# Blocks of 256 KB at the opening, statistics of two token tiles interleaved, and two 8-byte-per-partition reads from ScalarE's queue, in a decoder half on 8 cores

### What is the reference?

```python
def layernorm(x):
    return (x - mean(x)) / sqrt(var(x) + 1e-5)

def attention(x, w_qkv, w_o):                    # 16 heads of 128, 512 tokens, width 512
    qkv = einsum('bsh,hf->bsf', x, w_qkv)        # q, k, v: b h s d
    scores = einsum('bhqd,bhkd->bhqk', q, k) / sqrt(128)
    probs = softmax(scores, axis=-1)
    values = einsum('bhqk,bhkd->bhkd', probs, v) # column sums of probs times v
    return einsum('bsf,fh->bsh', values, w_o)

x = x + attention(layernorm(x), w_qkv, w_o)
x = x + cross_attention(layernorm(x), ctx, mask) # 64 memory tokens
x = x + router_and_ffn(layernorm(x), ...)        # W plus a rank-16 delta of the top 2 of 16 experts
```

### What does the change do?

The host packs the first head's weights as Q, K and V blocks of 256 KB each. SyncE loads tile 0, tile 1, Q weights, tile 2, tile 3, K weights, V weights, each by a transfer of 256 KB on a semaphore of its own. ScalarE issues two extra reads, of the first two floats of each partition row of the Q weights and of token tile 2, into a scratch tile that nothing reads. VectorE takes the statistics of tiles 2 and 3 between the low splits of tiles 0 and 1, and gives both variances in one instruction, and GpSimd takes both roots in one. VectorE, not GpSimd, makes the low part of the K weights. ScalarE takes the high part of Q ahead of that of tile 0. TensorE runs the three Q parts of own tokens first, then K and V parts, then turns tiles 2 and 3.

```diff
+        touched = sb("touched", [P, 2, 2])
...
             load_tokens(0)
             load_tokens(1)
-            sp.dma_start(w_raw[:, 0, Q:V].rearrange("p c n -> p (c n)"),
-                         A_wqk_first.rearrange("p c k d -> p (c k d)")).then_inc(w_first_loaded[Q], 16)
-
-            sp.dma_start(x_rows[:, NTO:NT].rearrange("p t d -> p (t d)"),
-                         A_x[OWN:SQ, :].rearrange("(p t) d -> p (t d)", t=NT - NTO)).then_inc(x_loaded[NTO], 16)
-            sp.dma_start(w_raw[:, 0, V], A_wv_first.rearrange("p k d -> p (k d)")).then_inc(w_first_loaded[V], 16)
+            load_first_weights(Q)
+            load_tokens(2)
+            load_tokens(3)
+            load_first_weights(K)
+            load_first_weights(V)
             load_weights(1)
...
+            sp.wait_ge(first_touched, 16 * 2)
             sp.wait_ge(stored, 16 * len(Y_PIECES))
...
-            first_root(0)
-            first_root(1)
+            pool.wait_ge(xn_ready, NTO)
             w_low(0, Q)
-            w_low(0, K)
-            first_root(2)
-            first_root(3)
-
-            pool.wait_ge(xn_ready, NT)
+            pool.wait_ge(var_ready, NTO + 1)
+            inverse_roots(rstd[:, NTO:NT], var_eps[:, NTO:NT], rstd_ready)
+
+            pool.wait_ge(w_split, 2)
             w_low(0, V)
...
             first_part(Q, q_own_ps[:, 0:OWN], own, HI, HI, True, False)
+            pe.wait_ge(w_split, Q + 1)
+            first_part(Q, q_own_ps[:, 0:OWN], own, LO, HI, False, False)
+            pe.wait_ge(x_split, NTO)
+            first_part(Q, q_own_ps[:, 0:OWN], own, HI, LO, False, True).then_inc(q_own_proj, 1)
             pe.wait_ge(w_hi, K + 1)
             first_part(K, k_ps[:, own], own, HI, HI, True, False)
-            pe.wait_ge(x_split, NTO)
-            first_part(Q, q_own_ps[:, 0:OWN], own, HI, LO, False, False)
             first_part(K, k_ps[:, own], own, HI, LO, False, False)
-            pe.wait_ge(w_split, Q + 1)
-            first_part(Q, q_own_ps[:, 0:OWN], own, LO, HI, False, True).then_inc(q_own_proj, 1)
-            pe.wait_ge(w_split, K + 1)
-            first_part(K, k_ps[:, own], own, LO, HI, False, True)
-            first_turn(2)
             pe.wait_ge(w_hi, V + 1)
             first_part(V, v_ps, own, HI, HI, True, False)
             first_part(V, v_ps, own, HI, LO, False, False)
+            first_turn(2)
             first_turn(3)
+            pe.wait_ge(w_split, K + 1)
+            first_part(K, k_ps[:, own], own, LO, HI, False, True)
             pe.wait_ge(x_hi, NT)
             first_part(K, k_ps[:, rest], rest, HI, HI, True, False)
+            first_part(K, k_ps[:, rest], rest, LO, HI, False, False)
             pe.wait_ge(w_split, V + 1)
             first_part(V, v_ps, own, LO, HI, False, True).then_inc(v_proj, 1)
-            first_part(K, k_ps[:, rest], rest, LO, HI, False, False)
...
+            for i, src in enumerate((A_w_first[Q].rearrange("p k d -> p (k d)"), A_x[OWN:OWN + P, :])):
+                act.dma_start(touched[:, i], src[:, 0:2]).then_inc(first_touched, 16)
...
+            w_high(0, Q)
             x_high(0)
-            w_high(0, Q)
             x_high(1)
...
-            first_statistics(0)
-            first_statistics(1)
-            first_norm(0)
-            first_norm(1)
+            for t in range(NTO):
+                stats = first_statistics(t)
+                aggregate = first_aggregate(t, stats)
+                first_variance(slice(t, t + 1), aggregate)
+            for t in range(NTO):
+                first_norm(t)
             x_low(0)
+            stats = [first_statistics(2)]
             x_low(1)
-            first_statistics(2)
-            first_statistics(3)
+            stats.append(first_statistics(3))
+            aggregates = [first_aggregate(t, stats[t - NTO]) for t in range(NTO, NT)]
+            first_variance(slice(NTO, NT), aggregates[-1])
             first_norm(2)
             first_norm(3)
+            dve.wait_ge(w_hi, K + 1)
+
+            dve.wait_ge(w_split, 1)
+            nc.vector.tensor_tensor(w_sp[:, 0, LO, K], w_raw[:, 0, K], w_sp[:, 0, HI, K].bitcast(fp32), ALU.subtract)\
+                .then_inc(w_split, 1)
```

More of the change, by code:

```diff
@@ L10, with decoder_half @@
 P = 128
-def decoder_half(nc, A_x, A_wqk_first, A_wv_first, A_wqkv, A_wo, A_WT, A_xaw, A_BT, A_rw2T, A_mem, A_memT, A_mask, A_bias, A_rb1,
+def decoder_half(nc, A_x, A_w_first, A_wqkv, A_wo, A_WT, A_xaw, A_BT, A_rw2T, A_mem, A_memT, A_mask, A_bias, A_rb1,
                  A_rb2, A_gates, out):
@@ L164, in decoder_half @@
         eT_ps = [score_ps[2], q_ps]
-        x_loaded = [sem(f"x_loaded{t}") for t in range(NT - 1)]
-        w_first_loaded = {Q: sem("w_first_qk_loaded"), V: sem("w_first_v_loaded")}
+        x_loaded = [sem(f"x_loaded{t}") for t in range(NT)]
+        w_first_loaded = [sem(f"w_first_loaded{c}") for c in range(3)]
         w_loaded = [sem(f"w_loaded{i}") for i in range(2)]
         wo_loaded = [sem(f"wo_loaded{i}") for i in range(2)]
+        first_touched = sem("first_touched")
         W_loaded = sem("W_loaded")
@@ L268, in wait_weights @@
             if h == 0:
-                eng.wait_ge(w_first_loaded[V if c == V else Q], 16)
+                eng.wait_ge(w_first_loaded[c], 16)
             else:
@@ L294, in load_out_weights, with load_first_weights @@
                 sp.dma_start(wo_raw[:, h % 2], A_wo[h]).then_inc(wo_loaded[h % 2], 16)
+            def load_first_weights(c):
+                sp.dma_start(w_raw[:, 0, c], A_w_first[c].rearrange("p k d -> p (k d)")).then_inc(w_first_loaded[c], 16)
             load_tokens(0)
             load_tokens(1)
-            sp.dma_start(w_raw[:, 0, Q:V].rearrange("p c n -> p (c n)"),
-                         A_wqk_first.rearrange("p c k d -> p (c k d)")).then_inc(w_first_loaded[Q], 16)
-            sp.dma_start(x_rows[:, NTO:NT].rearrange("p t d -> p (t d)"),
-                         A_x[OWN:SQ, :].rearrange("(p t) d -> p (t d)", t=NT - NTO)).then_inc(x_loaded[NTO], 16)
-            sp.dma_start(w_raw[:, 0, V], A_wv_first.rearrange("p k d -> p (k d)")).then_inc(w_first_loaded[V], 16)
+            load_first_weights(Q)
[3 more added lines that the diff above has]
+            load_first_weights(V)
             load_weights(1)
@@ L386, in _ @@
             link(nc.gpsimd.memset(minus_half[:, :], -0.5))
-            def first_root(t):
+            for t in range(NTO):
                 pool.wait_ge(var_ready, t + 1)
                 inverse_roots(rstd[:, t:t + 1], var_eps[:, t:t + 1], rstd_ready)
-            first_root(0)
-            first_root(1)
+            pool.wait_ge(xn_ready, NTO)
             w_low(0, Q)
-            w_low(0, K)
-            first_root(2)
-            first_root(3)
-            pool.wait_ge(xn_ready, NT)
+            pool.wait_ge(var_ready, NTO + 1)
+            inverse_roots(rstd[:, NTO:NT], var_eps[:, NTO:NT], rstd_ready)
+            pool.wait_ge(w_split, 2)
             w_low(0, V)
@@ L419, in _ @@
                     low(lo, raw, hi).then_inc(ffn_split, 1)
-            pool.wait_ge(var_ready, NT + 1)
+            pool.wait_ge(var_ready, NTO + 2)
             inverse_roots(mem_scale[:, :], var_eps[:, 0:NTO], rstd_ready)
-            pool.wait_ge(var_ready, NT + 2)
+            pool.wait_ge(var_ready, NTO + 3)
             inverse_roots(rstd[:, 0:NTO], var_eps[:, 0:NTO], rstd_ready)
@@ L647, in _ @@
                 factor(hidden_ps, hidden, k, LO, HI, False, False)
-            pe.wait_ge(rstd_ready, NT + 2)
+            pe.wait_ge(rstd_ready, NTO + 3)
             for t in range(NTO):
@@ L854, in first_statistics, with first_aggregate, first_variance @@
             def first_statistics(t):
[L855 to L858, removed]
+                dve.wait_ge(x_loaded[t], 16)
+                return mark(nc.vector.bn_stats(bn[:, t], x_rows[:, t]))
+            def first_aggregate(t, stats):
+                join(stats)
+                return mark(nc.vector.bn_aggr(mv[:, t], bn[:, t]))
+            def first_variance(of, aggregate):
+                join(aggregate)
+                nc.vector.tensor_scalar(var_eps[:, of], mv[:, of, 1], EPS, None, ALU.add).then_inc(var_ready, 1)
             def first_norm(t):
-                dve.wait_ge(rstd_ready, t + 1)
+                dve.wait_ge(rstd_ready, min(t, NTO) + 1)
                 nc.vector.tensor_scalar(norm_buf[:, t], x_rows[:, t], mv[:, t, 0:1], rstd[:, t:t + 1],
@@ L1032, in _ @@
                 link(nc.vector.tensor_reduce(mem_max[:, t:t + 1], ms_ps[t][:, 0:M], AX.X, ALU.max, negate=True))
-                dve.wait_ge(rstd_ready, NT + 1)
+                dve.wait_ge(rstd_ready, NTO + 2)
                 nc.vector.tensor_tensor(mem_bias[:, t:t + 1], mem_max[:, t:t + 1], mem_scale[:, t:t + 1], ALU.mult)\
@@ L1159 @@
     shared = {
-        "wqk_first": np.ascontiguousarray(wqkv[0, :, :2]), "wv_first": np.ascontiguousarray(wqkv[0, :, 2]),
+        "w_first": np.ascontiguousarray(wqkv[0].transpose(1, 0, 2, 3)),
```

### What did one profiled run look like?

The page is one execution under the profiler, slowest core; times in us unless marked ns, Lnnn a source line. Parts: engine busy times, 40 slices in busy tenths (PEclk is TensorE's granted clock), DMA queues, the critical chain, the costliest instruction groups (busy, mean ns, idle before and its releaser), DMA issues.

```text
span 226.9 us, 4342 instructions; the slowest of 8 cores (226.2 to 226.9 us)
## 1 busy us (share of the span) xinstructions
PE 218.7 (96%) x1114; PEld 181.2 (80%) x1114; DVE 143.6 (63%) x324; ACT 121.2 (53%) x275; POOL 139.8 (62%) x148
## 2 busy tenths in 40 slices
PE   7869999999999999999999999999999999998995
PEld 6559888888886888888888888888888888775994
DVE  2664666565798685647484747474747477467572
ACT  2335866464616675747474747474747454245210
POOL 1555576767675797887878787877778734010500
DMA  6934406583908140505050505050701010000002
GB/s 151 281 123 142 142 0 96 191 234 137 285 18 214 64 183 4 185 0 189 1 186 0 188 0 186 0 189 0 186 0 49 0 48 3 0 0 3 0 4 92
DMA packets 7033, 21.42 MB, mean 94 GB/s; under 512 B 1312, under 2 KB 1696, under 8 KB 6880
## 3 DMA queue, kind: packets, MB, share of 16 engines
q1 hardware_dynamic: 7008, 21.13, 30.4%
HBM read 20.61 MB, written 0.52 MB: 93 GB/s over the span
## 4 chain that ended last, share of the span: by engine, by line
PE 86%; DVE 4%; DMA 4%; issue 2%; ACT 1%; SPq 1%; POOL 0%; DVEq 0%; ACTq 0%; POOLq 0%
PE score_ps L464 18%; PE k_ps L436 6%; PE k_ps L435 6%; PE k_ps L437 6%; PE q_ps L435 6%; PE q_ps L437 6%; PE q_ps L436 6%; DMA x_rows<-in_x 4%; PE out_ps L437 3%; PE out_ps L435 3%; PE out_ps L436 3%; PE vc_ps L436 3%; PE vc_ps L437 3%; PE vc_ps L435 3%; PE score_ps L638 2%
## 5 line engine op out<-in xcount | busy, mean ns | idle before, releaser
L357 POOL TENSOR_TENSOR w_sp<-w_raw,w_sp 128x512 fp32r<-128x512 f32 x48 | 64.2, 1342 | 8.5 <-ACT w_sp L713 7.5
L884 DVE TENSOR_REDUCE negm<-score_ps 128x1 f32<-128x512 f32 x63 | 43.1, 690 | 36.3 <-PE score_ps L464 36.2
L747 ACT ACTIVATE E<-score_ps,negm 128x512 f32<-128x512 f32 x63 | 43.2, 688 | 27.7 <-DVE negm L884 27.7
L464 PE MATMUL score_ps<-qk 128*128 128x512 f32 x189 | 48.8, 393 | 0.5 <-ACT E L747 0.5
L464 PEld LDWEIGHTS score_ps<-qk 128*128 128x128 f32 x189 | 34.2, 188 | 7.9 <-issue 1.3
L903 DVE SCALAR_TENSOR_TENSOR acc<-E,rz,acc 128x256 f32<-128x256 f32 x45 | 26.2, 583 | 8.2 <-DVE rz L891 8.2
L713 ACT ACTIVATE w_sp<-w_raw 128x512 fp32r<-128x512 f32 x48 | 29.9, 624 | 1.5 <-DMA w_raw<-in_wv_first 1.5
L354 POOL TENSOR_TENSOR acc_sp<-acc,ones 128x256 fp32r<-128x256 f32 x15 | 9.2, 614 | 28.3 <-DVE acc L903 28.3
L435 PE MATMUL k_ps<-xT,w_sp 128*128 128x512 f32 x60 | 23.8, 396 | 0.0
L436 PE MATMUL k_ps<-xT,w_sp 128*128 128x512 f32 x60 | 23.7, 396 | 0.0
L436 PE MATMUL q_ps<-xT,w_sp 128*128 128x512 f32 x60 | 23.7, 396 | 0.0
(11 more groups left out here) (211 smaller groups left out, 424.7 us busy)
## 6 DMA issues: line engine op xcount, KB each, us to landing
w_raw<-in_wqkv SPq DMA_DIRECT2D x15, 768.0 KB, 5.7
wo_raw<-in_wo SPq DMA_DIRECT2D x16, 256.0 KB, 4.0
W_raw<-in_WT SPq DMA_DIRECT2D x1, 1024.0 KB, 7.6
xaw_raw<-in_xaw SPq DMA_DIRECT2D x1, 640.0 KB, 6.3
x_rows<-in_x SPq DMA_DIRECT2D x2, 256.0 KB, 3.1
w_raw<-in_wqk_first SPq DMA_DIRECT2D x1, 512.0 KB, 5.6
x_rows<-in_x SPq DMA_DIRECT2D x1, 512.0 KB, 8.6
BT_raw<-in_BT SPq DMA_DIRECT2D x1, 512.0 KB, 6.3
```

The costliest lines, as they stand in the source:

```text
L357: return nc.gpsimd.tensor_tensor(dst, src, hi.bitcast(fp32), ALU.subtract)
L464: return nc.tensor.matmul(score_bank(h, t)[:, :], qk[:, h % 2, 0, fq, t * P:(t + 1) * P], qk[:, h % 2, 1, fk, :], start=start, stop=stop)
L747: nc.scalar.activation(E[:, h % 2, t], score_bank(h, t)[:, :], ACT.Exp, bias=negm[:, h % 2, t:t + 1], accum_out=zsum[:, h % 2, t:t + 1])\
L884: nc.vector.tensor_reduce(negm[:, h % 2, t:t + 1], score_bank(h, t)[:, :], AX.X, ALU.max, negate=True).then_inc(max_ready, 1)
```

### How long did it take before?

| what | value |
|---|---|
| time, median of 3 runs | 228.24 us (227.75 to 228.65) |
| the profiled execution's time | 228.47 us |
| its span, slowest core | 226.9 us |
| spans of the 8 cores | 226.2 to 226.9 us |
| TensorE matmul busy | 218.7 us (96%) |
| TensorE share of the chain that ended last | 86% |
| VectorE, ScalarE, GpSimd busy | 143.6, 121.2, 139.8 us |
| granted clock, mean | 1.0 |
| TensorE, matmul busy between 13 and 14 us | 0.08 us |
| TensorE, matmul busy between 16 and 17 us | 0.28 us |

### What was expected?

TensorE's idle time in the opening was taken as the bound: 2.03 us to be had, less 0.75 us of new waits, gives 1.3 us, less 0.3 us for reads; 228.24 - 1.0 = 227.2 us, 8 in 10 between 226.3 and 228.4 us.

### What happened to the run time?

New time over old: 0.9954, so close to no change.

The changed kernel took 227.25 us (median of 8 runs) beside 228.32 us for the kernel before (8 runs), a ratio of 0.9954 with a 95% interval of 0.9939 to 0.9968: 1.07 us, or 0.46%, faster. On another occasion the same pair gave 227.28 and 228.19 us, 0.9945 (0.9921 to 0.9968).

The account below looks back on a forecast made before the run.

Parts of the forecast that it names:

- The opening, sized 1.0 us: Start of the kernel, up to the heads: less idle time of TensorE was to save 1.0 us in all.
- The work on TensorE was unchanged: Opening: matmul work stays the same, so only TensorE's idle time, at most 2.03 us, can be won.
- both waits: TensorE's opening: 1.19 us idle ahead of turning tile 2, 0.84 us ahead of the other tokens' K part.
- new waits: Opening after the change: about 0.55 us ahead of turning tile 2, 0.2 us for VectorE's K low split; 0.75 us.
- The cause of the waits: Opening: one transfer for tiles 2 and 3, 8.6 us from issue to landing, kept VectorE waiting 0.64 us.
- tile 2 behind 1.25 MB: Opening loads: tile 2 stands 0.75 MB behind the first byte instead of 1.25 MB, so its statistics can start earlier.
- The 16 heads keep what is won: The 16 heads behind the opening: bound by TensorE, they should keep the opening's gain.
- The reads, priced 0.3 us: Opening: two small reads, 256 tiny descriptors on the same DMA engines while tile 0 is loaded, take off 0.3 us.
- The way to slower: Opening: reads delay tile 0, K and V weights land a microsecond or more late; 229.0 us; slower by over 0.5%: 0.12.

### Why was the prediction right in its time and wrong in several of its steps?

The forecast was 227.2 us; 227.25 us was measured. That the sum came out is luck: two terms that it did not have, shorter heads and a longer tail, nearly cancelled, and so did errors in the terms of the opening.

**Main cause.** The measured 1.07 us has two sources and one loss. TensorE waited less in the opening, where work on own tokens now fills the time until the other tokens are ready: over the eight cores, the first scores started 0.83 us earlier (19.84 to 19.01 us). The 14 middle heads took 0.56 us less (159.25 to 158.69 us), and the tail took 0.39 us more. The gain in the heads is one that nobody meant: the scratch tile for the two small reads moves all buffers behind it by 32 bytes, and that tile alone, unused, on the kernel before gave 227.65 us against 228.22 us (ratio 0.9971, 0.9957 to 0.9986). With the whole change in place and only the tile moved behind all others the kernel took 227.84 us (0.9990, 0.9975 to 1.0005). Over the cores that ran at full clock, the median span was 226.3 us before, 225.6 us with the unused tile alone, 225.6 us with the whole change and the tile last, and 225.1 us with both: the two parts are of like size and add up.

**The opening, sized 1.0 us, measured 0.83 us.** The work on TensorE was unchanged and what counted was its idle time; that step held. The forecast took both waits from the slowest core, 1.19 + 0.84 = 2.03 us, set 0.75 us against them as new waits (0.55 us ahead of the turning of tile 2, 0.2 us for the low part of the K weights on VectorE), and took off 0.3 us for the reads. On seven of eight cores the first wait was 0.45 us, so there were only 1.3 us to be had. On the typical core there was no wait ahead of tile 2 and none for the K weights' low part. What was left was one wait of 0.19 us, and it was for ScalarE's high part of tile 3. So from the projections to the first scores the median core took 8.80 us instead of 9.76 us; and the projections started at 10.18 us instead of 10.02 us. Both sizes, what was to be had and what would be lost anew, were too large, and the difference of the two was nearly right. Over all executions an estimate from the spans at full clock, 226.31 - 225.10 = 1.21 us in all less the heads' 0.56 us and with the tail's 0.39 us added back, gives about 1.0 us for the opening.

**The cause of the waits: wrong.** The forecast put them down to one transfer for tiles 2 and 3. (It also had tile 2 behind 1.25 MB; by the order of the loads it was behind 1.0 MB, and is behind 0.75 MB now.) That was so on one core, where VectorE waited 0.64 us. On the other seven, VectorE took the third statistics straight behind its own low split of tile 1, so the order of instructions was the limit and not the transfer. The blocks alone, with all orders as before, gave 229.26 us against 229.19 us (1.0001, 0.9988 to 1.0013). They matter in another place: the new order puts the high part of Q ahead of that of tile 0 on ScalarE, and with the transfers of 512 KB put back (and no reads) the kernel took 228.68 us, against 227.42 us with blocks; in its trace ScalarE held tile 0 back until the weights were there. Part of that difference is a lower clock on some cores: at full clock the spans were 225.8 and 225.1 us. Neither the blocks nor TensorE's order alone (0.9987, 0.9972 to 1.0001) has the gain of the opening; which of the other orders gives the rest was not tested one by one.

**"The 16 heads keep what is won": wrong.** The heads took 0.56 us less and the tail 0.39 us more. The tail is longer, 40.95 to 41.03 us instead of 40.6 us, in every kernel that has the changed order on VectorE, GpSimd and ScalarE, with or without reads, blocks, or the shift of the tile, and not where only TensorE's order or only the transfers were changed. Most of it starts at one place: with the whole change and the tile last, GpSimd starts its last root 0.43 us behind the variance that it waits for, and 0.15 us behind it before. What runs beside its next additions, an instruction of VectorE (`half_z`), then takes 0.95 us and not 0.75 us. Why GpSimd starts later is open: the tail's code is the same, and no run took it apart.

**The reads, priced 0.3 us.** In the traces the first scores start 0.3 us later with the reads than without, but each trace is one execution, and the times side by side, 227.28 and 227.05 us, do not settle it. Over all executions of the two, the mean span of the cores at full clock is 225.10 us with the reads and 225.09 us without, which speaks for no cost. The Trainium skill ("DMA: Bandwidth & Descriptors", Issuing engines are not separate DMA queues) says that transfers started by different engines run on the same 16 DMA engines and interleave. The page of the changed kernel, where the reads are 288 packets on a queue of their own, does not contradict it; no run here isolates their wait.

**The way to slower** was late K and V weights. It showed where only the blocks were changed: 0.17 to 1.35 us of waiting for the K weights on six of eight cores. In the changed kernel TensorE has all three Q parts to do first, so it did not meet them on the typical core; there it was the Q weights that came late, on one core of the traced execution (start of the projections at 10.64 us). In another execution of the changed kernel the Q weights came at 10.12 us on one core. There TensorE stood 2.60 us, then ran at the lower clock level for the next 6 us, and the execution took 231.18 us. The forecast had no term for the clock.

### What carries over to other kernels?

When a change that moves work also adds a buffer, time the buffer alone, or put it behind all others: here a tile of 16 bytes that nothing used was worth 0.57 us by itself, and by the spans at full clock as much as all the reordering (0.7 us each). Read a wait on all cores before it is put down to a transfer: the slowest core of the profile waited 1.19 us for what the others waited 0.45 us for, with another cause. When the slowest core sets the time, compare also the spans of the cores at full clock: here they told two kernels apart that the times did not. And where an engine runs in program order, the size of a transfer and the place of its first reader have to be changed together.

### What did the runs show of the hardware?

- The place of SBUF tiles changes the pace of fp32r matmuls a little. With `w_raw` and all tiles behind it starting 32 bytes higher, the 512-column matmuls of scores and K took 2 ns less in the mean (393 to 391 ns, 396 to 394 ns), two of three groups of Q and the 256-column ones did not change, and 14 heads took 0.56 us less, in five kernels against four. `w_sp`, `qk` and `E` moved from odd multiples of 32 to multiples of 64, `acc` and `val_sp` the other way. Which tile does it, whether through TensorE's own reads or through another engine's, and whether 64 bytes is the boundary, was not tried. The Trainium skill ("SBUF — State Buffer", Operand start alignment) states that an fp32 operand may start at any multiple of 4 bytes, as a matter of what is legal; both placements keep to it, and the measured times differ.
- The time from issue to landing of one 256 KB block varies much from core to core: ScalarE took up the Q weights between 5.8 and 8.8 us on the eight cores of one execution, and the core that took them up last (8.79 us) was the one with the late opening.
- On some cores a long wait of TensorE in the opening was followed by a stretch at the lower of its two clock levels (1.2 GHz, not 2.4 GHz). After 2.60 us idle the granted clock was 0.50 from 12 to 18 us; after 1.49 and 1.35 us idle, in two other kernels, it was 0.53 to 0.62 from 12 to 16 us; after 1.19 us idle in the kernel before and 1.24 and 1.58 us in the changed kernel it stayed at 1.0. Each is one core of one execution, and what decides between them was not tried.
